# Graph stage: a block's TensorE work in five pieces between the counting matmuls, VectorE's additions placed by a table

## What was changed

TensorE's work on a block is cut into five pieces: the transposes, the first half of the source product (of two blocks earlier), the first half of the band product, the second half of the source product, the second half of the band product. The pieces of a band are spread evenly behind the quads of the next band from the third quad on. The number of matmuls and their sizes stay. VectorE's order follows a table, `ADDED_BY`, of the blocks that must be added by each batch of two quads; the diagonal is added at batch 4 (behind the additions) and no longer at batch 3 (ahead of them).

```diff
+PIECES = 5
+PIECES_AFTER = 2
-def blocks_upto(band, i):
-    n = quads_in(band + 1)
-    return BLOCKS_TO[band] + (BLOCKS_TO[band + 1] - BLOCKS_TO[band]) * (i + 1) // n
+def pieces_upto(band, i):
+    n, all_of_them = quads_in(band + 1), PIECES * (BLOCKS_TO[band + 1] - BLOCKS_TO[band])
+    return all_of_them * max(0, i + 1 - PIECES_AFTER) // (n - PIECES_AFTER)
...
+def added_by():
+    return [min(BLOCKS_TO[band + 1], BLOCKS_TO[band] + -(-pieces_upto(band, min(BATCH_Q * i + BATCH_Q, quads_in(band + 1)) - 1) // PIECES))
+            if band >= 0 else 0 for band in range(-1, BANDS - 1) for i in range(batches_in(band + 1))]
... VectorE
                             hot(band + 1, i)
...
-                            if i == 2 and band:
+                            if band >= 1 and i == min(2, n - 1):
                                 sum_band(band - 1)
-                            if i == 3:
-                                add_diagonal(band)
-                            upto = BLOCKS_TO[band] + -(-(to - BLOCKS_TO[band]) * (i + 1) // n)
-                            while c < upto:
+                            while c < ADDED_BY[BATCHES_TO[band + 1] + i]:
                                 add(c)
                                 behind(c)
                                 c += 1
+                            if band >= 0 and i == min(DIAG_USED // BATCH_Q, n - 2):
+                                add_diagonal(band)
... TensorE
-                    def to_sources(c):
+                    def to_sources(c, half):
                         band, t, n = BLOCKS[c]
                         nt = tiles_in(band)
+                        if half == 0:
+                            pe.wait_ge(item_read, ITEMS["block", c] + 1)
+                            if c >= 2:
+                                pe.wait_ge(src_added, c - 1)
+                        for j in range(half * nt, half * nt + nt):
+                            k, part = j // PARTS, j % PARTS
+                            last = nc.tensor.matmul(src_ps[:, c % 2, 0:n * P], v1p[:, part, band * CT + k, :],
+                                                    back[:, c % RING, k, 0:n, :], start=(j == 0), stop=(j == PARTS * nt - 1))
+                        if half:
+                            last.then_inc(src_ok, 1)
...
-                        def one_block(c):
-                            turn_block(c)
-                            product(BLOCKS[c][1], BLOCKS[c][2])
-                            if c >= LAG_BACK:
-                                to_sources(c - LAG_BACK)
+                        def block_part(c, which):
+                            nonlocal done
+                            _, t, count = BLOCKS[c]
+                            half = -(-count // 2)
+                            if which == 0:
+                                turn_block(c)
+                            if which in (1, 3) and c >= LAG_BACK:
+                                to_sources(c - LAG_BACK, which // 3)
+                            if which == 2:
+                                to_band(band, t, half, done)
+                                done += half
+                            if which == 4 and count > half:
+                                to_band(band, t + half, count - half, done)
+                                done += count - half
...
                         for i in range(n):
                             quad(band + 1, i)
...
                             if i == min(DIAG_USED, n - 1):
                                 diagonal()
-                            while c < blocks_upto(band, i):
-                                one_block(c)
-                                c += 1
+                            while piece < pieces_upto(band, i):
+                                block_part(BLOCKS_TO[band] + piece // PIECES, piece % PIECES)
+                                piece += 1
```

More of the change, by code:

```diff
@@ L110, in number_items @@
                 item("diagonal", band)
-            while band >= 0 and c < blocks_upto(band, i):
+            while band >= 0 and (c - BLOCKS_TO[band]) * PIECES < pieces_upto(band, i):
                 item("block", c)
@@ L117, in number_items @@
     return numbers
+def added_by():
+    return [min(BLOCKS_TO[band + 1], BLOCKS_TO[band] + -(-pieces_upto(band, min(BATCH_Q * i + BATCH_Q, quads_in(band + 1)) - 1) // PIECES))
+            if band >= 0 else 0 for band in range(-1, BANDS - 1) for i in range(batches_in(band + 1))]
 ITEMS = number_items()
+ADDED_BY = added_by()
 def quad_item(band, i):
@@ L674, in _ @@
                     code(0)
[L675 to L682, removed]
+                    c = 0
+                    for band in range(-1, BANDS - 1):
+                        n = batches_in(band + 1)
                         for i in range(n):
@@ L696, in _ @@
                                 c += 1
-                        if n == 0:
-                            sum_band(band - 1)
+                            if band >= 0 and i == min(DIAG_USED // BATCH_Q, n - 2):
+                                add_diagonal(band)
+                    for band in range(BANDS - 2, BANDS):
+                        if band == BANDS - 1:
                             add_diagonal(band)
-                        while c < to:
+                        while c < BLOCKS_TO[band + 1]:
+                            if c == BLOCKS_TO[BANDS - 1] + LAG_ADD:
+                                sum_band(BANDS - 2)
                             add(c)
@@ L827, in quad, with to_band @@
                         last.then_inc(item_ok, 1)
-                    def to_band(band, first_tile, n, start, stop):
-                        wide = tiles_in(band) * P
-                        for t in range(first_tile, first_tile + n):
-                            for part in range(PARTS):
[L834 to L837, removed]
+                    def to_band(band, first_tile, n, done):
+                        wide, tiles = tiles_in(band) * P, band * CT + tiles_in(band)
+                        if done == 0 and band >= 2:
+                            pe.wait_ge(dst_added, band - 1)
+                        for u in range(n):
+                            for part in range(PARTS):
+                                last = nc.tensor.matmul(dst_ps[:, band % 2, 0:wide], v1p[:, part, first_tile + u, :],
+                                                        counts[:, band % 2, first_tile + u, 0:wide],
+                                                        start=(done + u == 0 and part == 0),
+                                                        stop=(done + u == tiles - 1 and part == PARTS - 1))
+                        if done + n == tiles:
                             last.then_inc(dst_ok, 1)
@@ L882, in _ @@
                     for band in range(BANDS):
-                        c, to = BLOCKS_TO[band], BLOCKS_TO[band + 1]
                         n = quads_in(band + 1) if band + 1 < BANDS else 0
[L885 to L892, removed]
+                        pieces = PIECES * (BLOCKS_TO[band + 1] - BLOCKS_TO[band])
+                        done = piece = 0
                         def diagonal():
+                            nonlocal done
                             pe.wait_ge(diag_added, band + 1)
-                            product(band * CT, tiles_in(band))
-                        def one_block(c):
-                            turn_block(c)
-                            product(BLOCKS[c][1], BLOCKS[c][2])
-                            if c >= LAG_BACK:
-                                to_sources(c - LAG_BACK)
+                            to_band(band, band * CT, tiles_in(band), done)
+                            done += tiles_in(band)
+                        def block_part(c, which):
+                            nonlocal done
+                            _, t, count = BLOCKS[c]
[10 more added lines that the diff above has]
+                                done += count - half
                         for i in range(n):
@@ L918, in _ @@
                             diagonal()
-                        while c < to:
-                            one_block(c)
-                            c += 1
+                        while piece < pieces:
+                            block_part(BLOCKS_TO[band] + piece // PIECES, piece % PIECES)
+                            piece += 1
                     for c in range(len(BLOCKS) - LAG_BACK, len(BLOCKS)):
-                        to_sources(c)
+                        for half in range(2):
+                            to_sources(c, half)
                     pe.wait_ge(count_ok, 1)
```

## What the kernel has to compute

```python
def gnn(verts, edges, w0_w, w0_b, w1_w, w1_b):       # verts = layernorm(x), 6250 x 256
    verts_w0 = verts @ w0_w.T + w0_b                  # 256 wide
    verts_w1 = verts @ w1_w.T + w1_b                  # 128 wide
    src = jnp.concatenate([edges[:, 1], edges[:, 0]])
    dst = jnp.concatenate([edges[:, 0], edges[:, 1]])
    neighbor_sums = segment_sum(verts_w1[src], dst, num_segments=6250)
    return verts_w0 + jnp.pad(neighbor_sums, ((0, 0), (0, 128)))
x = x + gnn(layernorm(x), stack([src, dst], axis=1), ...)
x = x + ffn(layernorm(x), ...)                        # gelu, softmax gate, the chosen expert's product
```

## Where the time went without the edit

| | before |
|---|---|
| time, median of 3 runs | 1379.11 us (1375.74 to 1379.42) |
| time of the profiled execution | 1376.76 us |
| span of the profiled execution | 1374.7 us |
| mean granted TensorE clock | 0.958 of full speed |
| TensorE matmuls busy | 1156.9 us, 84% |
| VectorE busy | 801.6 us, 58% |
| ScalarE busy | 662.0 us, 48% |
| GpSimd busy | 192.6 us, 14% |

### One profiled run, no edit

How to read it: one execution, slowest core, us unless ns; L and a number is a source line. 1 busy time by engine, 2 the same in 40 slices (tenths; PEclk the granted TensorE clock), 3 DMA queues, 4 the chain that set the end, 5 groups by cost and what they waited for, 6 DMA issues and landing times. The chain is left out here.

```text
span 1374.7 us, 19343 instructions
## 1 busy us (share of the span) xinstructions
PE 1156.9 (84%) x7143; PEld 772.7 (56%) x7143; DVE 801.6 (58%) x1434; ACT 662.0 (48%) x806; POOL 192.6 (14%) x185
## 2 busy tenths in 40 slices
PE   5894677787888888888899499999998379999995
PEld 3561344444555555555565255555555368888885
DVE  5876897877777766776666333434333833333332
ACT  3553888777777666666654154454443001111110
POOL 3564000000000000000000000000000044444421
PEclk9996999999999999999999699999999689999998
DMA  7222677655554443443341535545323065555520
GB/s 244 77 80 85 230 226 171 193 157 129 121 113 103 110 109 87 93 97 82 78 85 36 187 137 200 205 180 201 134 107 154 1 260 183 186 181 166 184 89 13
DMA packets 255113, 188.08 MB, mean 137 GB/s; under 512 B 154147, under 2 KB 238372, under 8 KB 254896
## 3 DMA queue, kind: packets, MB, share of 16 engines
q1 hardware_dynamic: 191600, 100.36, 26.7%
q0 software_dynamic: 11984, 46.72, 10.0%
q10 hardware_dynamic: 51440, 39.79, 8.8%
HBM read 65.61 MB, written 85.20 MB: 110 GB/s over the span
## 5 line engine op out<-in xcount | busy, mean ns | idle before, releaser
L744 ACT CAST counts<-win_ps 128x980 f16<-128x980 f32 (+1 forms) x311 | 285.7, 978 | 151.0 <-PE win_ps L825 150.7
L825 PE MATMUL win_ps<-col_hot,src_hot 128*128 128x245 f16 x1258 | 185.4, 280 | 58.0 <-ACT counts L744 45.0
L1498 PE MATMUL down<-wd,HT 128*128 x896 | 204.6, 382 | 0.0
L1337 PE MATMUL r_up<-r_xT,w 128*128 128x512 f32 x416 | 196.8, 598 | 0.4 <-ACT r_work L1288 0.4
L638 DVE TENSOR_TENSOR col_hot<-cols,codes 128x1960 f16<-128x1960 f16 x164 | 192.5, 1174 | 0.0
L825 PEld LDWEIGHTS win_ps<-col_hot,src_hot 128*128 128x128 f16 x1258 | 115.7, 100 | 128.6 <-issue 32.6
L1498 PEld LDWEIGHTS down<-wd,HT 128*128 128x128 f32 x896 | 167.5, 192 | 20.9
L834 PE MATMUL dst_ps<-counts,v1p 128*128 128x384 f16 (+1 forms) x914 | 159.8, 316 | 0.6 <-DVE counts L653 0.6
L1475 ACT COPY HT<-e_tps 128x512 f32<-128x512 f32 x56 | 32.8, 586 | 256.3 <-PE e_tps L1486 256.3
L758 ACT COPY turned_back<-win_ps 128x1536 f16<-128x1536 f16 (+3 forms) x108 | 137.6, 1274 | 33.4 <-PE win_ps L849 26.5
L871 PE MATMUL src_ps<-turned_back,v1p 128*128 128x512 f16 (+3 forms) x600 | 140.6, 369 | 0.5 <-DVE sumT L662 0.5
(11 more groups left out here) (193 smaller groups left out, 1200.3 us busy)
## 6 DMA issues: line engine op xcount, KB each, us to landing
rows<-r_work SPq DMA_DIRECT2D x26, 1024.0 KB, 4.0
wd<-in_Wd SPq DMA_DIRECT2D x8, 1024.0 KB, 7.3
X<-in_x SPq DMA_DIRECT2D x13, 512.0 KB, 8.0
residual<-X SPq DMA_DIRECT2D x13, 512.0 KB, 2.8
r_work<-residual SPq DMA_DIRECT2D x13, 512.0 KB, 5.2
rows<-r_work SPq DMA_DIRECT2D x13, 512.0 KB, 3.4
kept<-counts ACTq DMA_DIRECT2D x1, 4416.0 KB, 15.0
kept<-counts ACTq DMA_DIRECT2D x1, 4128.0 KB, 13.9
```

The source lines that it names most:

```text
L744: last = nc.scalar.copy(counts[:, band % 2, :, at:at + full * WIN].rearrange("p h (w r) -> p h w r", r=WIN), win_ps[:, n % 2, 0:full, 0:WC ...
L825: last = nc.tensor.matmul(win_ps[:, n % 2, w, 0:WCOL], src_hot[:, b % HOTS, pair, :, half], col_hot[:, b % HOTS, pair, :, half], start=Tru ...
L1337: last = nc.tensor.matmul(up[:, j % 2, :], w1[:, k, j * P:(j + 1) * P], xT[:, k, :], start=(k == 0), stop=(k == K1 - 1))
L1498: last = nc.tensor.matmul(down[:, n % 3, 0:D], HT[:, n % 3, j, :], wd[:, j, ds(e * D, D)], start=(j == 0), stop=(j == KH - 1))
```

## On the chip

Faster: a run takes 4.8% less time than it did.

| | before | after |
|---|---|---|
| time, median | 1377.42 us (1375.72 to 1379.42, 4 runs) | 1310.85 us (1310.56 to 1312.03, 4 runs) |
| span of the profiled execution | 1374.7 us | 1308.9 us |
| TensorE matmuls busy | 1156.9 us, 84% | 1142.1 us, 87% |
| VectorE busy | 801.6 us, 58% | 800.9 us, 61% |
| ScalarE busy | 662.0 us, 48% | 660.1 us, 50% |

The ratio is 0.9518, with a 95% interval from 0.9502 to 0.9533. The change takes about 66.6 us away.

A forecast was written before the change was run, and what follows sets the result against it. Between 250 and 720 us no engine was full, TensorE nearest, its idle time mostly waits for ScalarE's copies. Gains 43 + 3 + 1 less 5 for new waits make 42 us: 1379 - 42 = 1337 us, range 1319 to 1361.

The forecast's parts named there:

- The main cause: Between 150 and 650 us TensorE waits 39.8 and 32.5 us for ScalarE's win_ps copies; products spread out cover them.
- The step that failed: Between 250 and 720 us TensorE's busy 397 us stays, as no arithmetic is removed; 397 / 0.93 = 427 us.
- a new share of 93%: Between 250 and 720 us TensorE goes from 84% to about 93% busy, 427 us in place of 470, gaining 43 us.
- The early bands: Before 250 us, later additions spare VectorE part of its 43.0 us of waits for last counts, perhaps 3 us.
- The term for new waits: A deduction of 5 us from the gain for waits that the change newly brings.
- The strongest way to a slower time: At each of 108 blocks TensorE waits 0.75 us for VectorE's sum: 81 us, so 1413 us; chance of slower 0.07.
- The 1 us behind the last bands: The stretch behind 720 us was to give a gain of about 1 us.

## Review

### Why the prediction had the cause right and the gain too small

The measured time is 1310.85 us. The prediction was 1337 us with a range down to 1319 us, so it missed on the fast side: about 66 us of gain against 42.

**The main cause.** The kernel before did a whole block (0.8 us of transposes and two products of 1.46 us) in one stretch of TensorE's order, and then counting groups and transposes close together. The counting groups and the transposes go through the two halves of `win_ps`, which ScalarE must copy out (0.98 us a group, 1.44 us a turned block). So ScalarE stood idle during the products, and TensorE waited for the copies afterwards. Pieces of 0.81 us between the counting groups put the copies beneath the products. With the block whole again, and all else of the change kept, the kernel took 1375.17 us, which is 0.9986 of before (0.9967 to 1.0006): no gain stands clear of the interval. Halving ScalarE's copy of the counts took 51 us from the kernel before and only 15 us from the changed one. The prediction named this cause, and it held.

**The step that failed: TensorE's busy time was taken as fixed.** The prediction divided the old 397 us of busy time between 250 and 720 us by a new share of 93%. The share came out right: between the last counts of band 5 and of band 16 TensorE is busy for 381.42 of 408.8 us in the changed kernel, which is 93.3%. That is in part luck, since nothing in the prediction derives the 93%. The 397 us was wrong, because the recorded busy time of the same work falls when TensorE stops less. Over the whole execution the same 7143 matmuls were recorded as 1156.9 us before and 1142.1 us after. Between the end of the first and of the last band's counting it was 483.4 us before and 467.8 after, 15.6 us less with only 7 matmuls fewer. Of this, 13.6 us fell in bands 6 to 16 (394.99 to 381.42 us, at a full granted clock in both); about 4 us of them are 29 matmuls that no longer lie in that stretch, and about 10 us are saved. Divided by the share of 93.3%, 10 to 13.6 us of busy time are 11 to 15 us of time, most or all of what the later bands gained beyond the forecast (56.1 us against 43).

The likely reason is that the old busy time held a part of each stop. A counting group of four matmuls behind which TensorE goes idle is recorded as 0.62 us (the group at 467.22 us of the kernel before); in an unbroken stream the next matmuls start 0.44 us after its start (442.48 and 442.92 us of the changed kernel). So a stop leaves about 0.17 us in the busy time. Between the same two ends TensorE's matmuls wait for another engine 214 times before and 126 times after, and 88 x 0.17 us is 15 us, near the 15.6 us that were found. This is an estimate; but the other runs go the same way, for the same 7143 matmuls: 1156.6 us with the blocks whole again, 1145.6 us with three pieces, 1142.0 us with the pieces spread from the first counting group of a band on.

The page Perfetto Trace Analysis of the Trainium skill (section Identifying the Most-Contended Engine) calls the busy share of matmuls a poor measure of how near TensorE is to its limit, and points to the share of weight loads among others. This trace agrees: in bands 6 to 16 the length fell by a factor of 1.137, the share of weight loads rose by a factor of 1.14 (54.4% to 62.1%), and the share of matmuls only by 1.10 (85.0% to 93.3%).

**The early bands were sized too small.** The prediction gave 3 us to them, since VectorE was busy for 86.64 of 100 us there; bands 1 to 5 gained 10.2 us, and VectorE reached 96.83 of 100 us. A busy share of 87% left 13% to gain, of which the prediction took a quarter. The granted clock between 150 and 250 us was 0.95 before and 1.00 after; what this gave was not separated, but with half of the copies left out of the changed kernel VectorE was busy for 99.10 of 100 us at a clock of 0.95.

**The term for new waits was sized too large.** The prediction took 5 us off for new waits, on top of the 7% of idle time that its 93% left. New waits did come: TensorE waited 8.2 us for copies of turned blocks between 150 and 650 us, and not at all before. But they lie within the idle time that the measured 93.3% leaves, and nothing more was lost. The strongest way to a slower time, that TensorE waits for VectorE's sum at the first source piece of all 108 blocks (81 us), did not occur: the wait for such a sum is 0.6 us in all over the execution. The 1 us behind the last bands did not come: the span behind the last counts is 643.3 us in both.

In sum, for the later bands 43 us were forecast and 56.1 us came, 42.4 us of idle time and 13.6 us of busy time; the early bands gave 7 us more than forecast, and the 5 us taken off for waits were not lost.

**What the other parts of the change do.** The later additions are no cause of their own. With the five pieces but the additions and the diagonal at their old places the kernel took 1328.73 us, 18 us more than with the table; with the table but whole blocks it gained 3 us, within its interval of none. The table lets VectorE make the 0/1 tiles in time for a TensorE that stops less: with the old places TensorE waited 17.9 us for them, with the table 0.9 us. The prediction gave its 3 us for the early bands to VectorE's shorter wait for a band's last counts, which was 43.0 us before and 9.5 us after. That wait costs nothing that was measured: with the pieces spread from the first counting group of a band on, it was 49.4 us, and the kernel took 1308.35 us, as fast as the changed one. Whether the additions or the diagonal make up the 18 us stays open.

**The size of a piece matters.** With three pieces (transposes, whole band product, whole source product) the kernel took 1334.84 us, 24 us more than with five, which is over a third of the gain. A whole product of 1.46 us outlasts a copy of 0.98 us: in one such place ScalarE stood idle for 1.74 us, and then TensorE waited 0.49 us for the copies. That run also changed the order of the two products, so not all of the 24 us is shown to be the length of the pieces.

### What to carry to other kernels

When two engines hand a double buffer back and forth, put the first engine's work that doesn't use the buffer between the hand-overs, in pieces about as long as the second engine's copy (here 0.81 us beside 0.98 us); one long stretch covered a single copy here. Size such a change by what a group takes in an unbroken stream (start to start) and not by the recorded busy time of TensorE, which here fell by 14.8 us with the stops. A change to the order of a feeding engine that is worth nothing clear of noise alone was worth 18 us here once the fed engine stopped less, so try the parts together as well as singly.

### What was not expected of the hardware

The records of TensorE's busy time depend on how often it stops: 14.8 us less for the same 7143 matmuls (1156.9 to 1142.1 us), at a mean granted clock of 0.958 and 0.959, while the weight loads' busy time moved the other way, from 772.7 to 776.1 us. The page Perfetto Trace Analysis of the Trainium skill (section Per-engine timelines, Tensor Engine Instruction) says that the end of a matmul is worked out from its size and not observed. A tail of fixed length behind each run of matmuls would go with both; no run here measured that tail by itself.
